# Gated attention and quantised MLP on eight cores: queries placed through memory, scores regrouped, weight parts on ScalarE

### What is the reference?

```python
x = x + tanh(g_xattn[0]) * L0_xattn(layernorm(x), ctx)   # 16 heads, softmax over 128 keys
x = x + tanh(g_ffn[0]) * einsum('bsd,ed->bse', layernorm(x), identity)
x = x + tanh(g_xattn[1]) * L1_xattn(layernorm(x), ctx, ctx)  # linear attention, 8 heads
x = x + tanh(g_ffn[1]) * L1_ffn(layernorm(x), ...)      # int8 style gate, up, down

def L0_xattn(x, source):
    q = conv1(x, to_q_w, to_q_b)
    k = v = einsum('bdm,mk->bdk', conv1(source, to_k_w, to_k_b), proj_k)
    prob = softmax(einsum('bdhn,bdhk->bhnk', qh, kh) / DH ** 0.5)
    msg = conv1(einsum('bhnk,bdhk->bdhn', prob, vh), merge_w, merge_b)
    h = relu(batchnorm(conv1(concat([x, msg]), mlp_w1, mlp_b1)))
    return conv1(h, mlp_w2, mlp_b2)
```

### What was edited?

- Queries: only the four `select` fills of the first stage stay. For the other three stages SyncE stores the two parts of the queries in a DRAM tensor (`queries`) and loads them from there into the layout of QS; the maxima of a stage wait for its three loads (`placed`). The layout of QS and KE goes with it: 96 rows of parts for a pair of heads and four shift rows. `select_key` has four fills in place of two, each half as long.
- TensorE's list: `query(1)` and `query(2)` come behind the first maxima; the W1A parts of `layer1(0, 0)` and `layer1(0, 1)` stand in the second round of maxima; `scores(1, 7)` and the others of the second half come ahead of the second half's layers; in the second half all W1A parts stand ahead of the W1M parts.
- The high parts of the gate and up weights go from VectorE to ScalarE, as those of the down weight were; ScalarE has `weight_high(GATE_OF, ...)` between the relus of the second half. The weight loads wait for PE's fills and not for the reads of the banks.
- The chains that form a scale (queries, keys, each weight) have one small VectorE operation less, and the small constants are loaded later.

```diff
-ROWS = 64
-KROWS = 3 * DH
+ROWS = 2 * DH
+KROWS = 3 * ROWS
...
-        return [(("sum", z), 5), (("message", z), 4)]
+        return [(("sum", z), (5, 0, 0, 5)[z]), (("message", z), (4, 1, 1, 4)[z])]
...
-        return [(("layer1", h, o), 6 + o % 2)], [(("layer1_message", h, o), None)]
+        return [(("layer1", h, o), (6, 7, 4, 5)[o])], [(("layer1_message", h, o), None)]
...
+    def select(p):
+        return [(("select", p), 6 + p % 2)]
+
+    order = [(("colsum",), 4), (("warm", WARM_SOURCE), None), (("source",), 6), (("key",), 7), (("qbound",), 5), (("ktop",), 4), (("query", 0), 0),
+             (("select_key", 0), 5), (("select_key", 1), 4), (("select_key", 2), 3), (("select_key", 3), 2)]
+    beside = [[(("query", 1), 2)], [(("query", 2), 3)], [(("query", 3), 2)], [(("value",), 3)], [(("w1m", 0), 2)] + turn(0),
+              [(("w1m", 1), 3), (("bias1",), 2)], halves("ctx_exp", 0, (3, 2)), [(("kv", 0), 5)] + halves("ctx_exp", 1, (3, 2))]
+    order += select(0) + select(1)
+    early = {GP: layer1(0, 0)[0], GP + 2: layer1(0, 1)[0]}
     for p in range(PAIRS):
-        order += maxima(0, p) + beside[p] + select((p + 2) // PAIRS, (p + 2) % PAIRS)
+        order += maxima(0, p) + beside[p]
+        if p + 2 < GP:
+            order += select(p + 2)
     for p in range(PAIRS):
         order += maxima(1, p)
-        if p + 2 < PAIRS:
-            order += select(1, p + 2)
         if p == 0:
-            order += turn(1)
+            order += [(("kv", 1), 4)] + turn(1)
         if p == GP:
             order += turn(2)
-        order += scores(0, p)
-    order += weigh(0) + turn(3) + scores(1, 0) + weigh(1)
-    for h in range(NH):
-        (x0, m0), (x1, m1), (x2, m2), (x3, m3) = [layer1(h, o) for o in range(HC)]
-        if h == 0:
-            order += x0 + scores(1, 1) + x1 + scores(1, 2) + m0 + m1 + [(("w_sums", IDENTITY_OF), 0)] + scores(1, 3) + x2 + m2 + weigh(2)
-            order += scores(1, 4) + x3 + scores(1, 5) + m3 + scores(1, 6)
-        else:
-            order += x0 + scores(1, 7) + layer2(0, 0) + weigh(3) + x1 + layer2(1, 0) + m0 + m1 + x2 + [(("w_sums", GATE_OF), 1)] + m2 + x3 + m3
-    order += layer2(0, 1) + layer2(1, 1) + [(("w_sums", UP_OF), 7)]
+        order += scores(0, p) + early.get(p, [])
+    (x0, m0), (x1, m1), (x2, m2), (x3, m3) = [layer1(0, o) for o in range(HC)]
+    order += weigh(0)[:1] + turn(3) + weigh(0)[1:] + scores(1, 0) + weigh(1) + scores(1, 1) + x2 + scores(1, 2) + x3 + m0
+    order += [(("w_sums", IDENTITY_OF), 0)] + scores(1, 3) + m1 + scores(1, 4) + weigh(2) + scores(1, 5) + m2 + scores(1, 6) + m3 + scores(1, 7)
+    (x0, m0), (x1, m1), (x2, m2), (x3, m3) = [layer1(1, o) for o in range(HC)]
+    order += x0 + x1 + weigh(3) + layer2(0, 0) + layer2(1, 0) + x2 + x3 + m0 + [(("w_sums", GATE_OF), 2)] + m1 + m2 + m3
+    order += layer2(0, 1) + [(("w_sums", UP_OF), 3)] + layer2(1, 1)
...
+    queries = nc.dram_tensor("queries", (STAGES, 2, P, HALF), F16, kind="Internal").ap()
...
+            def store_queries(z):
+
+                h, g = divmod(z, GROUPS)
+                sp.wait_ge(q_low, z + 1)
+                sp.dma_start(queries[z].rearrange("t p n -> p t n"), QHL[:, :, g, half_of(h)]).then_inc(queries_out, 16)
+
+            def place_queries(z):
+
+                h, g = divmod(z, GROUPS)
+                sp.wait_ge(queries_out, 16 * z if z == 1 else 16 * (STAGES - 1))
+                for s, t in enumerate((0, 1, 0)):
+                    sp.dma_start(QS[ROWS * s:ROWS * (s + 1), g * GP:(g + 1) * GP, half_of(h)],
+                                 queries[z, t].rearrange("(j r) n -> r j n", r=ROWS)).then_inc(placed[z], 16)
...
+                for j in range(GP):
+                    sp.dma_start(QS[KROWS:KROWS + 4, g * GP + j, half_of(h)], NMT[4 * j:4 * j + 4, z, :]).then_inc(nm_in[z], 16)
+
+            store_queries(1)
+            sp.wait_ge(queries_zero, 1)
+            place_queries(1)
+            sp.dma_start(W1A[:], w1a_t).then_inc(w1_in, 16)
+            store_queries(2)
+            store_queries(3)
+            place_queries(2)
+            place_queries(3)
+            sp.dma_start(W2T[:], w2_t).then_inc(w2_in, 16)
+            shifts(0)
+            for dst, src in SMALL:
...
+            def select(p):
+
+                to, done = claim("select", p)
+                pe.wait_ge(q_low, 1)
                 for t in range(2):
-                    last = mm(to[:], SELECT[:, 0, t, j, :], QHL[:, t, g, half_of(h)], t == 0, t == 1)
+                    last = mm(to[:], SELECT[:, 0, t, p, :], QHL[:, t, 0, half_of(0)], t == 0, t == 1)
...
+                if i == 0 and z == 0:
+                    wait_read(pe, "select", p)
+                elif i == 0 and p % GP == 0:
+                    pe.wait_ge(placed[z], 48)
...
+            def place_keys(q):
+
+                src, done = filled(act, "select_key", q)
                 for e in range(2):
-                    r = slice(ROWS * e, ROWS * (e + 1))
-                    last = nc.scalar.activation(KE[r, g * GP:(g + 1) * GP, e, :], src[r, :].rearrange("p (j k) -> p j k", j=GP), ACT.Identity, bias=SHIFT_ROWS[r])
+                    last = nc.scalar.activation(KE[:, 2 * q:2 * q + 2, e, :], src[:, 0:2 * LAND].rearrange("p (j k) -> p j k", j=2), ACT.Identity, bias=SHIFT_ROWS[e], scale=OF_HEAD[e])
...
-            def down_high(lot):
-
-                act.wait_ge(w_low[DOWN_OF], lot) if lot else act.wait_ge(w_low[UP_OF], LOTS)
-                act.wait_ge(w_chain[DOWN_OF], 6)
-                nc.scalar.activation(part(DOWN_OF, lot, 0), RAW[DOWN_OF][:, lot, :], ACT.Copy, scale=WUP[:, DOWN_OF:DOWN_OF + 1]).then_inc(w_high[DOWN_OF], 1)
+            def weight_high(w, lot):
+
+                if lot >= 2:
+                    act.wait_ge(w_low[w], lot - 1)
+                elif w != GATE_OF:
+                    act.wait_ge(w_low[w - 1], lot + 3)
+                act.wait_ge(w_chain[w], 5)
+                nc.scalar.activation(part(w, lot, 0), RAW[w][:, lot, :], ACT.Copy, scale=WUP[:, w:w + 1]).then_inc(w_high[w], 1)
...
             for k in range(2):
                 weight_rows(GATE_OF, k)
+            weight_rows(UP_OF, 0)
+            weight_high(GATE_OF, 0)
             relu(1, 0)
+            weight_rows(UP_OF, 1)
+            weight_high(GATE_OF, 1)
             relu(1, 1)
-            weight_rows(UP_OF, 0)
             relu(1, 2)
-            weight_rows(UP_OF, 1)
+            weight_high(GATE_OF, 2)
             relu(1, 3)
+            weight_high(GATE_OF, 3)
+            weight_rows(DOWN_OF, 0)
+            weight_high(UP_OF, 0)
+            weight_high(UP_OF, 1)
...
                 lots = list(enumerate(reversed(range(NT)) if w == IDENTITY_OF else range(LOTS)))[first:last]
                 for n, lot in lots:
-                    if n:
-                        dve.wait_ge(w_low[w], n)
-                    elif w in (UP_OF, DOWN_OF):
-                        dve.wait_ge(w_low[w - 1], LOTS)
-                    if w != DOWN_OF:
+                    if w == IDENTITY_OF:
+                        if n:
+                            dve.wait_ge(w_low[w], n)
                         nc.vector.tensor_scalar(part(w, lot, 0), RAW[w][:, lot, :], WUP[:, w:w + 1], None, ALU.mult).then_inc(w_high[w], 1)
                     dve.wait_ge(w_high[w], n + 1)
...
             weight_unit(GATE_OF)
-            weight_parts(GATE_OF)
+            weight_parts(GATE_OF, 0, 2)
             weight_bound(UP_OF)
+            weight_parts(GATE_OF, 2)
             residual(0, 1)
+            weight_unit(UP_OF)
...
-            for e in range(2):
-                wait_read(pool, "score", NH - 1, PAIRS - 1, e)
+            for use in (("score", NH - 1, PAIRS - 1, 0), ("score", NH - 1, PAIRS - 1, 1), ("message", STAGES - 2)):
+                filled(pool, *use)
             load_weight(GATE_OF, wg_t)
-            wait_read(pool, "message", STAGES - 2)
+            filled(pool, "message", STAGES - 1)
             load_weight(UP_OF, wu_t)
-            wait_read(pool, "message", STAGES - 1)
             load_weight(DOWN_OF, wd_t)
```

More of the change, by code:

```diff
@@ L148, in batch_program @@
         WQABS = start_view(D + CH)
-        BIG = sb("BIG", [P, 3 * LOTS + 1, N])
+        BIG = sb("BIG", [P, 3 * LOTS + 2, N])
         KE = BIG[:, 0, :].bitcast(F16).rearrange("p (q e k) -> p q e k", q=PAIRS, e=2)
         QS = BIG[:, 1:1 + LOTS, :].rearrange("p a n -> p (a n)").bitcast(F16).rearrange("p (q n) -> p q n", n=N)
-        PT = BIG[:, 1 + LOTS:, :].rearrange("p a n -> p (a n)").rearrange("p (z j e n) -> p z j e n", z=2, j=GP, e=2)
-        RAW = [BIG[:, 1 + LOTS * w:1 + LOTS * (w + 1), :] for w in range(3)] + [EARLY[:, 0:NT, :]]
+        PT = BIG[:, 1 + LOTS:1 + 3 * LOTS, :].rearrange("p a n -> p (a n)").rearrange("p (z j e n) -> p z j e n", z=2, j=GP, e=2)
+        RAW = [BIG[:, 2 + LOTS * w:2 + LOTS * (w + 1), :] for w in range(3)] + [EARLY[:, 0:NT, :]]
         def part(w, lot, t):
@@ L204, in batch_program @@
         COLS = sb("COLS", [1, LAND]); BKR = sb("BKR", [1, D])
```

(85 more changed lines are left out.)

127 lines of the change are left out of this document (52 added, 75 removed).

### What did one profiled run look like?

One profiled execution on the slowest core, in us unless ns is written; L12 is line 12 of the kernel. 1 busy time (PEld: TensorE's weight loads), 2 busy tenths in 40 slices (PEclk: granted clock), 3 DMA queues, 4 the chain that ended last, 5 costly groups with the idle time before them and its releaser, 6 DMA issues.

```text
span 210.0 us, 2886 instructions; the slowest of 8 cores (206.1 to 210.0 us)
## 1 busy us (share of the span) xinstructions
PE 186.9 (89%) x1074; PEld 102.9 (49%) x1074; DVE 156.1 (74%) x279; ACT 97.0 (46%) x139; POOL 26.3 (13%) x33
## 2 busy tenths in 40 slices
PE   8979799999898897799999989899999888868872
PEld 8866335587443233334334434454568686434330
DVE  0045789865797770799699798979978778698984
ACT  2002753753896758536226741660540655683110
POOL 3001000087010100000501001100000331600000
PEclk9999999999999999999999999999999979999999
DMA  4999781000649190000199950000000000000013
GB/s 112 185 391 319 197 265 60 3 3 25 179 102 284 59 361 2 0 3 0 12 298 336 316 239 2 0 0 3 0 0 3 0 3 0 0 0 0 2 56 147
DMA packets 6703, 20.84 MB, mean 99 GB/s; under 512 B 737, under 2 KB 1058, under 8 KB 6690
## 3 DMA queue, kind: packets, MB, share of 16 engines
q0 software_dynamic: 2976, 11.53, 16.9%
q1 hardware_dynamic: 3282, 8.06, 12.5%
q10 hardware_dynamic: 432, 1.07, 1.9%
HBM read 19.55 MB, written 1.05 MB: 98 GB/s over the span
## 4 chain that ended last, share of the span: by engine, by line
PE 47%; DVE 16%; ACT 6%; issue 3%; POOL 0%; DVEq 0%; ACTq 0%
PE bank L308 47%; DVE NMAX L953 2%; DVE BIG L1104 2%; DVE SUMS L973 2%; DVE BIG L1102 1%; ACT QHL L701 1%; ACT QT L604 1%; DVE H L1125 1%; DVE H L1129 1%; DVE AM L1131 1%; ACT EXPS L686 1%; DVE BIG L958 1%; ACT QHL L688 1%; ACT BIG L651 1%; ACT QHL L713 1%
## 5 line engine op out<-in xcount | busy, mean ns | idle before, releaser
L953 DVE TENSOR_REDUCE NMAX<-bank 128x4 f32<-128x512 f32 x32 | 20.4, 683 | 5.6 <-PE bank L308 5.5
L651 ACT ACTIVATE BIG<-bank,SCALE 128x512 f32<-128x512 f32 x32 | 20.1, 681 | 7.5 <-PE bank L308 7.4
L308 PE MATMUL bank<-EARLY,XN 128*128 128x512 f16 x96 | 21.5, 379 | 0.3 <-ACT XN L667 0.3
L308 PE MATMUL bank<-BIG 128*128 128x256 f16 (+1 forms) x96 | 19.2, 310 | 2.0 <-DVE KV L926 0.6
L973 DVE RECIPROCAL SUMS<-bank 128x512 f32<-128x512 f32 x4 | 13.4, 3356 | 4.6 <-PE bank L308 4.6
L308 PE MATMUL bank<-ONES 128*128 128x128 f32 x108 | 15.8, 314 | 1.0 <-POOL ONES L1268 1.0
L1104 DVE SCALAR_TENSOR_TENSOR BIG<-BIG,WUP 128x1024 f16<-128x1024 f32 x12 | 15.3, 1275 | 1.6 <-ACT BIG L707 1.3
L308 PE MATMUL bank<-BIG,QT 128*128 128x512 f16 x64 | 14.5, 379 | 2.2 <-ACT QT L604 2.2
L308 PEld LDWEIGHTS bank<-ONES 128*128 128x128 f32 x108 | 15.2, 227 | 1.8 <-POOL ONES L1268 1.0
L701 ACT ACTIVATE QHL<-BIG 128x2048 bf16<-128x2048 f32 x6 | 11.4, 1906 | 9.4 <-DMA BIG<-in_wg_t 9.4
L308 PE MATMUL bank<-XN,W1A 128*128 128x512 f32 x32 | 15.2, 599 | 0.0
(11 more groups left out here) (191 smaller groups left out, 327.6 us busy)
## 6 DMA issues: line engine op xcount, KB each, us to landing
EARLY<-in_ident_t POOLq DMA_DIRECT2D x2, 2048.0 KB, 10.4
BIG<-in_wg_t POOLq DMA_DIRECT2D x2, 1024.0 KB, 8.6
BIG<-in_wu_t POOLq DMA_DIRECT2D x2, 1024.0 KB, 14.0
BIG<-in_wd_t POOLq DMA_DIRECT2D x2, 1024.0 KB, 13.1
XA<-in_x ACTq DMA_DIRECT2D x2, 512.0 KB, 12.2
EARLY<-in_ctx_t SPq DMA_DIRECT2D x2, 512.0 KB, 11.9
EARLY<-in_ctx_in SPq DMA_DIRECT2D x1, 1024.0 KB, 15.3
out<-XA SPq DMA_DIRECT2D x4, 256.0 KB, 2.7
```

What stands on the lines that cost most here:

```text
L308: return nc.tensor.matmul(dst, l, r, start=first, stop=last, **kw)
L651: nc.scalar.activation(PT[:, z % 2, p % GP, e, :], src[:], ACT.Exp, scale=SCALE[:]).then_inc(done, 1)
L953: nc.vector.tensor_reduce(NMAX[:, t:t + 2, 2 * p:2 * p + 2], src[:].rearrange("p (t e k) -> p t e k", t=2, k=LAND), AX_X, ALU.max, negate= ...
```

### What were the times without the change?

| | before |
|---|---|
| median of 3 runs | 212.11 us |
| the profiled execution's own time | 211.82 us |
| its span on the slowest core | 210.0 us |
| spans of the 8 cores | 206.1 to 210.0 us |
| PE busy | 186.9 us (89%) |
| DVE busy | 156.1 us (74%) |
| ACT busy | 97.0 us (46%) |
| POOL busy | 26.3 us (13%) |
| share of PE in the chain that ended last | 47% |

### What was predicted before the run?

The prediction took TensorE to bound the kernel nearly everywhere the change acts. Its terms, -6.0 - 1.0 + 0.5 + 2.0 = -4.5 us and about -0.5 us for scale chains, gave 207.1 us, range 203.3 to 210.6 us.

### Faster or slower?

The kernel now needs 5.5% more time.

The changed kernel took 223.61 us (median of 4 runs, 223.22 to 234.09), the kernel before beside it 211.87 us. The ratio is 1.055 (95% interval 1.048 to 1.062): 5.5% slower, where 207.1 us and 2.4% faster were forecast.

A forecast was written before the change was run, and what follows sets the result against it.

The forecast's parts named there:

- 5.4 to 7.1 us of TensorE go: Select fills: removing 12 of 16, 24 of 32 matmuls, frees this much TensorE time; counted as -6.0 us.
- The queries' trip is hidden, apart from half a microsecond: Queries to DRAM and back: hidden behind two queries and the value product, except perhaps at the second stage; +0.5 us.
- The W1A parts fill holes, 1 us: Second maxima round: moved W1A parts use TensorE idle time, 1.8 us there; counted as -1.0 us.
- The wait before layer2(0, 1) could grow by up to 3 us; I count 2: Second half's relus: three high parts and sums on ScalarE delay the last relu, lengthening today's 0.96 us wait; +2.0 us.
- The last 45 us hardly change: End of the kernel: dependent chains of both engines, expected to stay nearly as they were; no term in the sum.
- The half microsecond for shorter scale chains: Chains that form a scale: expected to save about 0.5 us by being shorter.
- The way to the other side: Strongest slower case: DRAM trip some 2 us late at each of three stages, blocked relus costing 3 us; about 215 us.

### Why was the prediction wrong?

The change made the kernel 5.5% slower (211.87 to 223.61 us) because the new work lists of the engines left TensorE waiting at three places: in the first maxima round, before the scores of the second half, and before the second half's `layer2`. Behind the last two waits its granted clock fell to half (1.2 in place of 2.4 GHz) on all eight cores, and in the first round on six. Putting the lists back, with the high parts of the gate and up weights on VectorE again, brought the ratio down although the trip of the queries, the twelve selects less and TensorE's list behind the first round were kept. It went from 1.055 to 1.012, and with the small constants loaded early again to 1.005. The step that failed is the one that treated the moved work as free and put only one wait, without the clock, into the sum: it added 2.0 us for that wait and 0.5 us for the trip of the queries, and on the median core 14.5 us came on top.

- **"5.4 to 7.1 us of TensorE go."** A little less, and it did not decide. Twelve select fills at 0.43 us are 5.2 us, where the sum took 6.0. Summed over eight stretches of the median core, the work taken away and moved comes to -5.1 us.
- **Queries and small work moved between the maxima, which the prediction did not price.** The first maxima came 3.5 us earlier, as the two queries taken from in front of them explain, but the round behind them took 29.8 us in place of 24.4. The prediction looked at TensorE alone there. VectorE has to cut each query into parts between two maxima, for three queries now and for two before, and it waited 1.52 us for the first of them; so TensorE waited about 1 us at each of two pairs, where it had waited 0.21 us. On six cores the clock fell too (0.91 on the slowest core from 20 to 60 us); the two cores whose clock stayed at 1.00 took 28.4 us, so 3.6 of the 5.0 us lost here are there without any fall of the clock. With the round's lists as before, and the trip through memory kept, it took 22.7 us and the kernel 219.85 us.
- **"The queries' trip is hidden, apart from half a microsecond."** Right: in no trace does TensorE wait for these loads. With the trip kept and the round's lists put back the round was 1.7 us shorter than before the change.
- **"The W1A parts fill holes, 1 us."** At most 0.4 us of it. The second round took 0.9 us more, where full price for the two parts less five selects is 1.3 us. What they save later is nearly what they cost here. The 1.8 us of idle time were read in the stretch from 60 to 75 us, but the round ends at 65.9 us, and 1.04 us of them stand behind it, at 71.3 us.
- **"The wait before layer2(0, 1) could grow by up to 3 us; I count 2."** The mechanism and the wait were right: 0.96 us became 3.71 us. Its price was not. Behind it eight matmuls ran 5.37 us in place of 3.67 us, and on VectorE the up weight's scale (1.3 us) stood ahead of the norm's statistics, for which TensorE then waited 1.76 us in place of 0.54. From the gate sum's fill to the identity product the median core lost 5.7 us. With the weight part as before, the kernel took 217.90 us; the wait was still 2.65 us then, and on seven of eight cores the clock still fell behind it.
- **The identity weight's sums one exponential pair earlier were not in the sum at all.** ScalarE waited 2.85 us for the weight's DMA with TensorE's next scores behind it; TensorE stood 2.98 us and the group of four behind it ran 3.62 us in place of 1.88. Put back alone, it gave 1.7 points (221.03 us), with an interval that overlaps that of the changed kernel.
- **"The last 45 us hardly change."** Nearly so. The last 77 us grew by 1.5 us on the median core. With the weight part back they took 76.9 us in place of 78.6, but with nothing except the identity weight's sums put back they took 77.4 us too, so the cause is not separated. The half microsecond for shorter scale chains was not measured by itself.
- **The way to the other side** named blocked relus, but its larger part was a DRAM trip that is late at each stage, and that did not happen. It came to 215 us, 8.6 us too few, as it knew neither of the other two places nor the clock.

The clock's share was measured by itself. Dummy matmuls in the waits took nothing away and added 38 matmuls, and the kernel took 219.95 us, 3.7 us less; the clock stayed at full rate in the last two of the three places on all cores. In the three places the median core took 5.3 us less, about a third of the 14.5 us; the rest is the waits. In the whole time less of it shows, as the earlier arrival ran into a wait of 3.0 us for the shift rows.

The Trainium skill, "TensorE: Matmul & The Clock Gate", section "What's actually happening", states that the default state is throttled and activity releases the throttle. The traces agree: groups of four took 3.62 us behind a wait and 1.88 us in dense work, and with dummies in the waits the clock stayed at 1.00.

A fourth wait was hidden behind the others. The 4 KB shift rows of the second stage arrived late while the small constants, which the change loads later, were in flight: 3.4 us of TensorE's time with the first round put back. With the constants early as before it was gone on all cores, and the second round fell from 15.8 to 14.0 us. The Trainium skill, "DMA: Bandwidth & Descriptors", section "Issuing engines are not separate DMA queues", says that transfers started by different engines run on the same 16 DMA engines and interleave. The measured fall agrees with that; it does not separate the order in one queue from sharing between queues.

Open: with all four put back the kernel is 0.5% slower than before (213.49 us, 1.001 to 1.010), though twelve selects are gone, and its median core is not faster either (208.3 us, and 207.9 before, over ten executions of each). The traces show three places where the gain is lost:

- A wait of 2.65 us for the last relu stays, and on seven of eight cores the eight matmuls behind it still take 5.31 to 5.37 us; the two stretches there take 18.8 us in place of 15.8. TensorE's list now has the W1M parts of the second half in a row, and two sums of 1.90 us stand between the relus; that this grouping causes it is read from the timeline and was not tried by itself.
- With the first round put back, two queries share banks with the last key fills, and TensorE waits 1.55 and 0.76 us for the copies of the keys; another choice of banks was not tried.
- On the slowest core ScalarE waits for the DMA of the identity weight's second half until 78.6 us, and until 79.4 us before the change; TensorE waits 2.84 us for the sum made from it, where it waited 2.21 us before. Work taken away ahead of that point pays little on this core.

### What carries over to other kernels?

When work is moved in a tuned list, price each stretch for all engines: what must ScalarE and VectorE finish between two of TensorE's fills, and which item in an in-order list waits for a DMA with something urgent behind it. Count for each new wait of TensorE both the wait and the slow matmuls behind it. If the clock row of the profile is flat before a change, a new dip in it shows where to look first, and a few dummy matmuls in the wait tell the clock's cost from the wait's.

### What did the runs show of the hardware?

- Waits of about 1 us each, two in a row, were enough for a fall on the slowest core (0.96 and 1.04 us, then `w1m(0)` at 3.09 us), while in the kernel before single waits at the identity sum, 2.21 and 2.26 us on two cores and 1.10 to 1.38 us on the others, left the clock at 1.00 around them. So the length of a single wait does not tell whether the clock falls.
- The same program meets the same wait with and without a fall on different cores. With the weight part put back, the wait before `layer2(0, 1)` was 2.65 us on every core, and behind it the clock fell on seven of them. In the changed kernel the clock of 20 to 60 us was 0.91 on two cores, 0.96 on four and 1.00 on two. The spans were 206.1 to 210.0 us before the change and 215.3 to 221.7 us after it. Of the 3.5 us by which the slowest core lies behind the median, 2.1 us stand ahead of the first maxima and 1.2 us in that round.
- Adding 38 useless matmuls made the kernel 3.7 us faster (ratio 1.055 to 1.035).
